# A planner's transfer engines as a resource, a stack batch in two SyncE steps, and new orders

## The chip, the cores and the metric

The kernel runs on one core of one Trainium2 chip. The metric is the device time of one execution, in microseconds (us); the number given for a kernel is the median of its runs. Engines are called PE (TensorE matmul), DVE (VectorE), ACT (ScalarE), POOL (GpSimd) and SP (SyncE, which here only issues transfers).

## The reference

Eight elements of 512 tokens x 256 features go through four blocks, each with a residual:

```python
x = x + L0_attn(layernorm(x))   # 16 heads of 16; softmax over the own and the previous segment of 64 keys,
                                # plus a linear part: states k^T v of earlier segments, weighted by decayed
                                # column sums of the full causal softmax; mixed by sigmoid(terrace_mix)
x = x + L0_ffn(layernorm(x))    # silu gate MLP 256 -> 704 -> 256, inputs and weights quantised to FP4 in blocks of 16
x = x + L1_attn(layernorm(x))   # causal attention, 16 heads, q/k/v with LoRA, ALiBi
x = x + L1_ffn(x)               # layernorm, 256 -> 1024 -> silu -> 256 with int8 weights and scales, halved
```

## The kernel before

**Stages and turns.** The work on an element is cut into five stages: 0 layernorm, q/k/v and stack of the first attention; 1 the first attention; 2 the fp4 MLP; 3 the second attention; 4 the int8 MLP. A turn works on several elements at once, each at another stage (`LAG`: stage 0 on element n + 1, stages 1 and 2 on element n, 3 on n - 1, 4 on n - 2). There are eleven turns, -1 to 9. Turns 2 to 6 have all five stages and share one order; the others fill and drain. All engines meet at the end of a turn (`wait_turn`).

**The planner.** For each turn `Steps` lists what each engine does, as steps with a duration, the steps that they come after, the PSUM banks that they take and free, and `late`, the time from the end of a step until a step on another engine can see it. Steps of one `stream` on one engine keep their order. `Turn.plan` is a list scheduler: again and again it takes the step that can start first, and among those that can start together the one of the highest `level`, the longest path behind it plus the stream's offset in the table `EARLIER`. The result is one order per engine (`self.order`), and each engine's program is written out in that order by `drive`, which moves named generators on. The planned times set the order and nothing else: on the chip, semaphores decide when a step starts, and each engine takes its steps strictly in order.

**The stack.** Scores are one matmul over a stack ST of bf16 parts of q and k (96 rows), row maxima (3 rows, 96 to 98) and ALiBi rows. ACT and DVE split q and k into three bf16 parts in PT (L1230, L1234, L1596, L1601), and SP copies them into ST: for each half of the heads `hh` and each side `x` a batch of six transfers of 128 KB (L801), preceded for layer 1, `x` = 0 by one transfer of alibi rows (L799). In the plan such a batch is the SP step `("place", L, hh, x)` of 3.3 us, late 2.6; readers wait for it through `placed`. There is one ST for both attentions: layer 1's half can only be placed when layer 0's tiles of that half are through, and the other way round. L901 and L902 are the score matmuls of `front0` and `front1`, L979 those of the tiles `P0`, L1006 of `P1`. Their maxima come in through L824 (SP, `rows`), from MXT (ACT, L1324).

**Closing an attention** (`close0`, `close1`). ACT copies the value sums from PSUM to QV (`cp`, L1364), issues the gather of the divisors, ZC <- QV, on its own queue (`zc`, L1369), DVE takes the reciprocal (`C`, L1707), SP writes ZC to DRAM (`zo`, L816), ACT reads it back spread over features (`rd`, L1376), and DVE multiplies (L1717, or L1719 and L1721). Then the output matmuls `out0`, `out1` (L1031).

**The fp4 MLP.** Per chunk of 128 tokens: gate and up matmuls (L1141), tanh on ACT (L1395), two products and ten quantising steps on DVE (L1775, L1780, L1464 to L1475), PE transposes (`hqT`, L1154) that ACT copies out (L1403, L1404), and the down matmuls (L1161).

Other transfers with a `late` in the plan: x in (`x0`, 4.0) and out (`store`, 4.0), max rows (`rows`, 2.3), the gather (`zc`, 2.8), divisors out and back (`zo` 2.6, `rd` 3.0), states to KVB (`kb`, L810, 2.6).

Of the kernel before, what the change touches and what calls it, by code (L numbers as in the profile page):

```python
# [31 lines left out]
P = 128  # L32
NC = T // P
# [28 lines left out]
PE_COLUMN = 1 / 2400  # L62
# [40 lines left out]
def banks_of(key):  # L103
# [23 lines left out]
}  # L127
# [10 lines left out]
class Steps:  # L138
# [62 lines left out]
    def begins(self, L):  # L201
        b, t = f"begin{L}", f"tok{L}"
# [5 lines left out]
        for hh in range(2):  # L208
            for x in range(2):
                key = ("qk", L, hh, x)  # L210
                self.add("PE", b, key, 1.8, [("ACT", ("hT", L))], 1)
                self.add("ACT", b, ("p1", L, hh, x), 0.6, [("PE", key)] + (self.placed(1, hh) if L == 0 else []))
                if L == 0 and x == 0:
                    self.add("DVE", b, ("qs", hh), 0.72, [("ACT", ("p1", L, hh, x)), ("PE", ("lin", hh))])
                self.add("DVE", b, ("ra", L, hh, x), 0.75, [("ACT", ("p1", L, hh, x))])
            for x in range(2):
                self.add("ACT", b, ("p2", L, hh, x), 0.6, [("DVE", ("ra", L, hh, x))])
                self.add("DVE", b, ("rb", L, hh, x), 0.72, [("ACT", ("p2", L, hh, x))], frees=("qk", L, hh, x))
                last = ("P", 0, 7 + 8 * hh) if L == 1 or 3 not in self.stages else ("P", 1, 15 + 16 * hh)
                self.add("SP", b, ("place", L, hh, x), 3.3, [("DVE", ("rb", L, hh, x)), ("PE", last)], late=2.6)  # L220
        for c in range(TOKEN_STEPS[L]):
# [5 lines left out]
    def placed(self, L, hh):  # L227
        return [("SP", ("place", L, hh, x)) for x in range(2)]

    def first_input(self):  # L230
        self.add("ACT", "x0", ("x0",), 0.6, [("PE", ("hT", 1))], late=4.0)
        self.layernorm("ln0", lambda n: [("ACT", ("x0",))] if n == 0 else [])
        self.begins(0)

    def attention(self, L):
# [4 lines left out]
        for g, (i, heads) in enumerate(SCORE_GROUPS):  # L240
            q, c, pr = tile_of(i)
            w, n = P * (c + 1), len(heads)
# [17 lines left out]
        for q in range(4):  # L260
            h = q // 2
            last = max(g for g, (i, _) in enumerate(SCORE_GROUPS) if i // 8 == q)
            parts = f"parts{L}"
# [4 lines left out]
            self.add("ACT", parts, ("mxc", L, q), 0.5, [("PE", ("mx", L, q))], frees=("mx", L, q))  # L268
            self.add("SP", parts, ("rows", L, q), 0.55, [("ACT", ("mxc", L, q))], late=2.3)
            if L == 0:  # L270
# [6 lines left out]
            for k in range(tiles):  # L277
# [3 lines left out]
                cost = 4.3 * w + 50 if L == 0 else 2 * w + 70  # L281
                self.add("PE", f"P{L}", ("P", L, i), cost * PE_COLUMN, [("SP", ("rows", L, q))], 2)
                self.add("ACT", f"P{L}", ("pe", L, i), (4 * w if L == 0 else 2 * w) * 0.83e-3 + 0.08,
# [3 lines left out]
                if L == 0 or k % 2 == 1:  # L287
# [6 lines left out]
                     + ([("DVE", ("C", 0, 1, 3))] if L == 1 else [("PE", ("lo", 2))]))  # L294
            self.add("ACT", f"close{L}", ("zc", L, q), 0.8, [("ACT", ("cp", L, q))], late=2.8)
            if q % 2 == 0:
                continue
            self.add("DVE", f"close{L}", ("C", L, h, 0), 0.56, [("ACT", ("zc", L, q))])
            if L == 0:
                self.add("DVE", f"close{L}", ("C", L, h, 1), 0.24, [("DVE", ("C", L, h, 0))])  # L300
            self.add("SP", f"close{L}", ("zo", L, h), 1.15, [("DVE", ("C", L, h, 1 - L))], late=2.6)
            self.add("ACT", f"close{L}", ("rd", L, h), 1.2, [("SP", ("zo", L, h))], late=3.0)
            self.add("DVE", f"close{L}", ("C", L, h, 2 - L), 0.75, [("ACT", ("rd", L, h))] + ([("PE", ("o", 0, NC - 1))] if L == 1 else []))
            if L == 0:
                self.add("DVE", f"close{L}", ("C", L, h, 3), 0.7, [("DVE", ("C", L, h, 2)), ("ACT", ("linc", h))])
                for m, (c, r, count) in enumerate(STATE_PIECES):
                    n = len(STATE_PIECES) * h + m
                    self.add("POOL", "keys", ("wk", n), 0.25 + 0.2 * count, [("ACT", ("wTc", q - 1)), ("ACT", ("wTc", q))]
                             + ([("PE", ("kv", *divmod(n - 2, len(STATE_PIECES))))] if n >= 2 else []))
                    self.add("PE", "kv", ("kv", h, m), 0.31, [("POOL", ("wk", n))], 1 if m == 0 else 0)  # L310
                self.add("DVE", "state", ("ks", h), 0.3, [("PE", ("kv", h, LAST_PIECE))], frees=("kv", h))
                self.add("SP", "state", ("kb", h), 2.3, [("DVE", ("ks", h)), ("PE", ("lin", h - 1))], late=2.6)
                self.add("PE", "kv", ("lin", h), 1.6, [("SP", ("kb", h))], 1)
                self.add("ACT", "lin", ("linc", h), 0.75, [("PE", ("lin", h))], frees=("lin", h))
        for c in range(NC):
            self.add("PE", f"out{L}", ("o", L, c), 0.9, [("DVE", ("C", L, 1, CLOSE_STEPS[L] - 1))], 1)
            self.add("DVE", f"out{L}", ("oa", L, c), 0.35, [("PE", ("o", L, c))] + ([("ACT", ("store",))] if L == 1 and c == 0 else []),
                     frees=("o", L, c))
# [18 lines left out]
    def mlp_int8(self):  # L337
# [8 lines left out]
        for c in range(NC):  # L346
            self.add("PE", "fc", ("z", c), 3.5, [("DVE", ("y", 7, 1))], 1)
            self.add("DVE", "fc", ("z", c, 0), 0.36, [("PE", ("z", c))], frees=("z", c))
            self.add("DVE", "fc", ("z", c, 1), 0.34, [("DVE", ("z", c, 0))])
        self.add("ACT", "store", ("store",), 0.6, [("DVE", ("z", NC - 1, 1))], late=4.0)  # L350


class Turn:
# [37 lines left out]
    def plan(self, steps):  # L391
# [4 lines left out]
        level = {s: us + earlier.get(s.stream[1], 0) for s, us in level.items()}  # L396
        self.order = {e: [] for e in ("PE", "ACT", "DVE", "POOL", "SP")}
        self.bank, self.turn_at_bank, self.had_banks, self.new_banks, self.fills = {}, {}, {}, {}, []
# [107 lines left out]
def build(nc, a, out):  # L506
# [10 lines left out]
    with ctx:  # L517
# [220 lines left out]
        with nc.Block() as block:  # L738

            @block.sync  # L740
            def _(sp):
# [33 lines left out]
                def turn(now):  # L775
# [10 lines left out]
                    def place(L):  # L786
                        for hh in range(2):
                            heads = slice(8 * hh, 8 * hh + 8)
                            done = stacked[L][hh].sem
                            for x in range(2):  # L790
# [7 lines left out]
                                if L == 1 and x == 0:  # L798
                                    sp.dma_start(ST[PARTS:ALIBI_AT, 0, heads, :], MXT[12:15, :].unsqueeze(1).to_broadcast([3, 8, T])).then_inc(done, 16)  # L799
                                for n, part in enumerate(((0, 1, 2, 0, 0, 1), (0, 1, 0, 2, 1, 0))[x]):  # L800
                                    sp.dma_start(ST[n * DH:(n + 1) * DH, x, heads, :], PT[:, hh, x, part, :]).then_inc(done, 16)  # L801

# [1190 lines left out]
```

## Time and profile before

| | |
|---|---|
| time, median of 3 runs | 1870.88 us (1870.56 to 1875.59) |
| the profiled execution, its own time | 1875.64 us |
| its span, first to last instruction | 1873.6 us |
| PE busy | 1594.4 us, 85% of the span |
| DVE busy | 1382.5 us, 74% |
| ACT busy | 880.2 us, 47% |
| POOL busy | 339.2 us, 18% |
| mean granted PE clock | 0.917 of full speed |

How to read it: busy times of different engines overlap, so their shares do not add up to one. The granted clock is the share of full speed (2.4 GHz) that PE was given while it worked. A wait of an engine is idle time in front of one of its instructions, put down to what came last. The start of each turn is marked by a small memset of DVE at L1821: -1 at 15.3 us, 0 at 46.0, 1 at 228.6, 2 at 432.4, 3 at 652.0, 4 at 866.9, 5 at 1082.5, 6 at 1300.3, 7 at 1516.2, 8 at 1718.9 and 9 at 1828.4 us. Times in the rows count from the start of the span.

### The profile page before, as it was taken

To read this page: it belongs to the slowest core of one execution; us is meant where nothing else is said; L and a number is where in the kernel's file an instruction comes from. 1 tells how busy PE (TensorE), PEld (TensorE's weight loads), DVE (VectorE), ACT (ScalarE), POOL (GpSimd) and SP (SyncE) were. 2 spreads that over 40 slices of the span, in tenths; PEclk is the share of its full clock that TensorE was granted. 3 is DMA by queue.
4 is the path that set the end of the run, shared out by engine and by line. 5 is a ranking of instruction groups with operands and counts; after the bars stand their busy time and mean duration, and the time that the engine had idled before them with its cause. 6 is when DMAs were issued, how large, how long until landed. Compare 5 with 4: busy or idle time off the path is not lost. (4 is left out here: it accounts for less than half of the span.)

```text
span 1873.6 us, 30864 instructions
## 1 busy us (share of the span) xinstructions
PE 1594.4 (85%) x10576; PEld 898.1 (48%) x10576; DVE 1382.5 (74%) x3936; ACT 880.2 (47%) x2123; POOL 339.2 (18%) x643
## 2 busy tenths in 40 slices
PE   3775787978989789988999889997899889897896
PEld 1343434444554535544464535544465445545454
DVE  6895786868858687778877787677877686687634
ACT  2651184626725276434736266352745355452341
POOL 2141022300222011310313012310213101230020
PEclk9797889988999889998999979998899989898898
DMA  9416007060334203350241403351041603300500
GB/s 202 57 42 96 12 3 95 21 75 13 53 62 55 43 7 60 56 86 13 37 72 35 61 13 59 59 72 26 16 66 38 85 13 42 59 17 10 69 31 12
DMA packets 102809, 90.94 MB, mean 49 GB/s; under 512 B 28991, under 2 KB 94959, under 8 KB 102639
## 3 DMA queue, kind: packets, MB, share of 16 engines
q1 hardware_dynamic: 83326, 67.48, 25.6%
q10 hardware_dynamic: 19328, 21.50, 4.1%
q8 instruction: 85, 1.39, 0.3%
q14 instruction: 70, 0.57, 0.1%
HBM read 26.16 MB, written 4.72 MB: 16 GB/s over the span
## 5 line engine op out<-in xcount | busy, mean ns | idle before, releaser
L901 PE MATMUL ps<-ST 111*128 111x256 bf16 (+7 forms) x1024 | 282.9, 332 | 92.0 <-DMA ST<-PT 40.6
L1285 ACT ACTIVATE E<-ps,NM 128x256 f32<-128x256 f32 (+3 forms) x512 | 258.6, 515 | 85.6 <-DVE NM L1625 43.7
L1669 DVE TENSOR_REDUCE TM<-ps 128x1 f32<-128x384 f32 (+3 forms) x384 | 215.1, 594 | 95.7 <-PE ps L902 93.1
L1618 DVE TENSOR_REDUCE BM<-ps 128x8 f32<-128x512 f32 (+2 forms) x384 | 228.0, 594 | 23.2 <-PE ps L902 21.7
L1884 POOL TENSOR_SCALAR_AFFINE_SELECT E<-E 128x512 f32<-128x512 f32 x128 | 84.8, 663 | 826.9 <-ACT E L1303 826.7
L901 PEld LDWEIGHTS ps<-ST 96*128 96x128 bf16 (+1 forms) x1024 | 105.9, 105 | 250.4 <-ACT E L1285 71.7
L902 PE MATMUL ps<-M,idb 128*128 128x128 bf16 x1024 | 219.8, 238 | 0.0
L1317 ACT ACTIVATE E<-ps 128x1024 f32<-128x1024 f32 (+3 forms) x256 | 167.2, 703 | 68.1 <-PE ps L1006 34.9
L1894 POOL TENSOR_SCALAR_AFFINE_SELECT E<-E 128x256 f32<-128x256 f32 x256 | 125.8, 499 | 397.1 <-ACT E L1317 394.6
L1141 PE MATMUL ps<-WgT,hTB 128*128 128x352 f32 x512 | 172.3, 493 | 10.9 <-ACT mlp L1404 9.3
L1141 PEld LDWEIGHTS ps<-WgT,hTB 128*128 128x128 f32 x512 | 103.8, 207 | 73.1 <-issue 17.4
L1303 ACT ACTIVATE E<-ps 128x768 f32<-128x768 f32 (+1 forms) x128 | 95.9, 756 | 86.9 <-PE ps L979 51.3
L916 PE MATMUL ps<-E,U 128*32 128x448 f32 (+3 forms) x1024 | 112.5, 513 | 21.3 <-DVE U L1639 21.1
L1172 PE MATMUL ps<-hTB,w 128*128 128x512 f32 x256 | 126.4, 623 | 4.1 <-ACT E L1303 2.3
L874 PE MATMUL ps<-hT,Wqkv 128*128 128x512 f32 x256 | 126.0, 622 | 3.7 <-ACT hT L1213 3.5
L1877 POOL TENSOR_TENSOR WV<-VP,WT 128x384 f32<-128x384 f32 (+2 forms) x112 | 82.2, 757 | 204.8 <-ACT WT L1346 142.3
L1179 PE MATMUL ps<-w,mlp 128*128 128x256 f32 x512 | 116.7, 383 | 2.3 <-DVE mlp L1802 2.1
L902 PEld LDWEIGHTS ps<-M,idb 128*128 128x128 bf16 x1024 | 109.0, 106 | 11.8 <-issue 7.3
L1006 PE MATMUL ps<-ST 111*128 111x256 bf16 (+3 forms) x512 | 101.6, 303 | 8.4 <-ACT E L1317 5.6
L1403 ACT ACTIVATE mlp<-ps 128x640 f32<-128x640 f32 x32 | 22.5, 704 | 177.3 <-PE ps L1154 164.0
L1179 PEld LDWEIGHTS ps<-w,mlp 128*128 128x128 f32 x512 | 95.2, 190 | 19.4 <-DVE mlp L1802 3.1
L1285 ACT ACTIVATION_READ_ACCUMULATOR E<-ps,NM 128x1 f32 x512 | 104.2, 203 | 0.0
(171 smaller groups left out, 2746.7 us busy)
## 6 DMA issues: line engine op xcount, KB each, us to landing
ST<-PT SPq DMA_DIRECT2D x384, 128.0 KB, 8.1
QV<-z_rows ACTq DMA_DIRECT2D x64, 128.0 KB
xn_keys<-in_x ACTq DMA_DIRECT2D x8, 512.0 KB, 4.3
xA<-in_x ACTq DMA_DIRECT2D x8, 512.0 KB, 3.9
QV<-QV SPq DMA_DIRECT2D x32, 128.0 KB, 2.1
out<-xC ACTq DMA_DIRECT2D x8, 512.0 KB, 6.7
w<-in_fc_q SPq DMA_DIRECT2D x2, 1024.0 KB
KVB<-YT SPq DMA_DIRECT2D x64, 28.0 KB, 2.1
```

The source lines that it names most:

```text
L874: mm = pe.matmul(slot(now, key), Wqkv[L][:, k, x * D + hh * P:x * D + (hh + 1) * P], hT[:, k, :], start=(k == 0), stop=(k == 1))
L901: pe.matmul(d, ST[0:K, 0, p, c * P:(c + 1) * P], ST[0:K, 1, p, 0:w], start=True, stop=False)
L902: mm = pe.matmul(d[:, c * P:w], idb[:, :], M1[:, :], start=False, stop=True)
L916: mm = pe.matmul(ps[32 * j:32 * j + 32, KW_BANK, 0:w], U[:, ring, j % 2, :], E[:, ring, j % 2, 0:w], start=(c == NC - 1), stop=(c == 0), s ...
L1141: mm = pe.matmul(slot3(now, key)[:, h, 0:FF0 // 2], hTB[:, k, c * P:(c + 1) * P], WgT[:, which, k, h * (FF0 // 2):(h + 1) * (FF0 // 2)], s ...
L1172: mm = pe.matmul(slot(now, key)[:, 0:T], w1[:, k, m * P:(m + 1) * P], hTB[:, k, :], start=(k == 0), stop=(k == 1))
L1179: mm = pe.matmul(slot(now, key)[:, 0:D], yT[:, m, c * P:(c + 1) * P], w2[:, m, :], start=(m == 0), stop=(m == 7))
L1285: ins = act.activation(E[:, i % 4, jj, 0:w], slot(now, key)[:, n * T // 2:n * T // 2 + w], ACT.Exp, bias=NM[:, i % 4, jj:jj + 1], accum_ou ...
L1317: act.activation(E1[:, i % 4, :, 0:w], slot3(now, key)[:, :, 0:w], ACT.Exp).then_inc(frees(now, key), 1)
L1618: return bm, counted(dve.tensor_reduce(bm, d.rearrange("p a (g n) -> p a g n", n=SEG), X, ALU.max))
L1669: dve.tensor_reduce(TM[:, c, positions], d, X, ALU.max, negate=True).then_inc(frees(now, key), 1)
L1894: pool.affine_select(tile, tile, [[0, 2], [1, P]], ALU.is_ge, 0.0, 0, -1).then_inc(masked[1].sem, 1)
```

## The change

The planner gets a sixth resource, "DMA". Nothing is issued from it: its order is never written out. A transfer that used to be an SP or ACT step with a long `late` is now that step with `late` 0 followed by a DMA step with a duration and a shorter `late`; readers come after the DMA step. DMA steps exclude each other in the plan. A batch of stack pieces takes 5.2 us of the resource, x in 3.4, out 2.4, a gather 0.5, divisors out 1.0 and back 1.7, states 0.6, max rows 0.2.

A batch on SP is two steps: `place` (0.6 us) with the waits and the first piece (and the alibi rows where there are some), and `more` (3.0 us) with the other five. The plan may put another SP step between them. The landing comes after `place`; no reader comes after `more`.

The table `EARLIER` has new offsets for every stream of every turn, so all orders are made anew. The semaphores and the instructions themselves stay as they are.

```diff
 EARLIER = {
...
     2: {...
-        'P0': 99, 'P1': 117, 'V0': -119, 'close0': -132, 'close1': -120, 'exp': -56, 'gate': 100, 'keys': 43,
-        'max0': 34, 'out0': 6, 'out1': -104, 'parts1': 60, 'state': 39, 'store': -116, ...
+        'P0': 85, 'P1': 39, 'V0': -66, 'close0': 13, 'close1': -136, 'exp': 43, 'gate': 25, 'keys': 153,
+        'max0': -19, 'out0': -71, 'out1': -146, 'parts1': 107, 'state': 119, 'store': 14, ...
...
-                self.add("SP", b, ("place", L, hh, x), 3.3, [("DVE", ("rb", L, hh, x)), ("PE", last)], late=2.6)
+                self.add("SP", b, ("place", L, hh, x), 0.6, [("DVE", ("rb", L, hh, x)), ("PE", last)], late=0.0)
+                self.add("DMA", b, ("land", L, hh, x), 5.2, [("SP", ("place", L, hh, x))], late=1.6)
+                self.add("SP", b, ("more", L, hh, x), 3.0)
...
     def placed(self, L, hh):
-        return [("SP", ("place", L, hh, x)) for x in range(2)]
+        return [("DMA", ("land", L, hh, x)) for x in range(2)]
...
-        self.add("ACT", "x0", ("x0",), 0.6, [("PE", ("hT", 1))], late=4.0)
-        self.layernorm("ln0", lambda n: [("ACT", ("x0",))] if n == 0 else [])
+        self.add("ACT", "x0", ("x0",), 0.6, [("PE", ("hT", 1))], late=0.0)
+        self.add("DMA", "x0", ("land", "x"), 3.4, [("ACT", ("x0",))], late=1.5)
+        self.layernorm("ln0", lambda n: [("DMA", ("land", "x"))] if n == 0 else [])
...
-            self.add("SP", parts, ("rows", L, q), 0.55, [("ACT", ("mxc", L, q))], late=2.3)
+            self.add("SP", parts, ("rows", L, q), 0.55, [("ACT", ("mxc", L, q))], late=0.0)
+            self.add("DMA", parts, ("land", L, q), 0.2, [("SP", ("rows", L, q))], late=2.1)
...
-            self.add("ACT", f"close{L}", ("zc", L, q), 0.8, [("ACT", ("cp", L, q))], late=2.8)
+            self.add("ACT", f"close{L}", ("zc", L, q), 0.8, [("ACT", ("cp", L, q))], late=0.0)
+            self.add("DMA", f"close{L}", ("gathered", L, q), 0.5, [("ACT", ("zc", L, q))], late=2.2)
...
-            self.add("DVE", f"close{L}", ("C", L, h, 0), 0.56, [("ACT", ("zc", L, q))])
+            self.add("DVE", f"close{L}", ("C", L, h, 0), 0.56, [("DMA", ("gathered", L, q))])
...
-            self.add("SP", f"close{L}", ("zo", L, h), 1.15, [("DVE", ("C", L, h, 1 - L))], late=2.6)
-            self.add("ACT", f"close{L}", ("rd", L, h), 1.2, [("SP", ("zo", L, h))], late=3.0)
+            self.add("SP", f"close{L}", ("zo", L, h), 1.15, [("DVE", ("C", L, h, 1 - L))], late=0.0)
+            self.add("DMA", f"close{L}", ("out", L, h), 1.0, [("SP", ("zo", L, h))], late=2.0)
+            self.add("ACT", f"close{L}", ("rd", L, h), 1.2, [("DMA", ("out", L, h))], late=0.0)
+            self.add("DMA", f"close{L}", ("back", L, h), 1.7, [("ACT", ("rd", L, h))], late=1.8)
...
-                self.add("SP", "state", ("kb", h), 2.3, [("DVE", ("ks", h)), ("PE", ("lin", h - 1))], late=2.6)
-                self.add("PE", "kv", ("lin", h), 1.6, [("SP", ("kb", h))], 1)
+                self.add("SP", "state", ("kb", h), 2.3, [("DVE", ("ks", h)), ("PE", ("lin", h - 1))], late=0.0)
+                self.add("DMA", "state", ("land", h), 0.6, [("SP", ("kb", h))], late=2.0)
+                self.add("PE", "kv", ("lin", h), 1.6, [("DMA", ("land", h))], 1)
...
-        self.add("ACT", "store", ("store",), 0.6, [("DVE", ("z", NC - 1, 1))], late=4.0)
+        self.add("ACT", "store", ("store",), 0.6, [("DVE", ("z", NC - 1, 1))], late=0.0)
+        self.add("DMA", "store", ("land", "out"), 2.4, [("ACT", ("store",))], late=1.5)
...
-        self.order = {e: [] for e in ("PE", "ACT", "DVE", "POOL", "SP")}
+        self.order = {e: [] for e in ("PE", "ACT", "DVE", "POOL", "SP", "DMA")}
...
                                 for n, part in enumerate(((0, 1, 2, 0, 0, 1), (0, 1, 0, 2, 1, 0))[x]):
+                                    if n == 1:
+                                        yield ("more", L, hh, x)
                                     sp.dma_start(ST[n * DH:(n + 1) * DH, x, heads, :], PT[:, hh, x, part, :]).then_inc(done, 16)
```

## Rows read from the trace of the kernel before

**Rows 1.** The page: the span, and busy time by engine.
```profile
span 1873.6 us, 30864 instructions
PE 1594.4 (85%) x10576; PEld 898.1 (48%) x10576; DVE 1382.5 (74%) x3936; ACT 880.2 (47%) x2123; POOL 339.2 (18%) x643
```

**Rows 2.** Turns 1, 3, 7: length, busy PE PEld DVE ACT POOL, clock, DMA share, GB/s.
```profile
228.60:432.40 203.80, 168.86 (x1213) 92.36 (x1212) 151.27 (x437) 102.38 (x255) 39.19 (x74) 0.90 0.33 47
652.00:866.90 214.90, 194.16 (x1317) 109.91 (x1317) 166.30 (x485) 109.01 (x265) 38.60 (x74) 0.94 0.29 47
1516.20:1718.90 202.70, 181.42 (x1276) 101.09 (x1275) 154.50 (x450) 102.14 (x248) 41.30 (x74) 0.94 0.18 32
```

**Rows 3.** Waits of PE, turn 3: in total, times, longest.
```profile
PE ps L901 <- DMA ST<-PT: 1.2, 1, 1.2
```

**Rows 4.** Waits of DVE, turns 2 to 6, a row each.
```profile
DVE ZC L1707 <- DMA ZC<-QV: 10.1, 2, 8.3
...
DVE ZC L1707 <- DMA ZC<-QV: 8.3, 2, 6.6
...
DVE ZC L1707 <- DMA ZC<-QV: 8.9, 2, 7.8
...
DVE ZC L1707 <- DMA ZC<-QV: 8.8, 2, 7.9
...
DVE ZC L1707 <- DMA ZC<-QV: 7.9, 2, 7.5
```

**Rows 5.** Timeline of SP, turn 3: start, us, what.
```profile
808.44 17.51 SPq L801 DMA_DIRECT2D ST<-PT  x24
```

**Rows 6.** Timeline of ACT, turn 3.
```profile
823.75 0.56 ACTq L1369 DMA_DIRECT2D ZC<-QV  x1
```

**Rows 7.** Timeline of DVE, turn 3, around the reciprocal.
```profile
826.92 0.89 DVE L1780 SCALAR_TENSOR_TENSOR mlp<-mlp,ps 128x704 f32<-128x704 f32 x1
834.45 0.55 DVE L1707 RECIPROCAL ZC<-ZC 64x64 f32<-64x64 f32 x1 [6.65 <-DMA ZC<-QV]
...
844.45 0.68 DVE L1717 TENSOR_TENSOR YT<-QV 128x512 f32<-128x512 f32 x1
```

**Rows 8.** Timeline of PE, the same stretch.
```profile
828.89 4.90 PE L1141 MATMUL ps<-WgT,hTB 128*128 128x352 f32 x16
...
842.42 1.51 PE L1154 MATMUL ps<-idf,mlp 128*128 128x128 f32 x6 [5.84 <-DVE mlp L1775]
843.72 6.93 PE L1141 MATMUL ps<-WgT,hTB 128*128 128x352 f32 x16
```

**Rows 9.** Busy time by stretch, ten us after the stall.
```profile
842.00:852.00 10.00, 9.58 (x26) 6.14 (x27) 9.66 (x16) 1.62 (x3) 0.00 (x0) 0.71 0.00 2
```

**Rows 10.** Timelines of ACT and DVE, turn 3: the gather with no burst.
```profile
766.86 0.57 ACTq L1369 DMA_DIRECT2D ZC<-QV  x1
...
768.70 0.55 DVE L1707 RECIPROCAL ZC<-ZC 64x64 f32<-64x64 f32 x1 [1.69 <-DMA ZC<-QV]
```

**Rows 11.** Queues from 823 to 835 us: packets, MB, share of 16 engines.
```profile
q1 hardware_dynamic: 1576, 1.43, 96.1%
q10 hardware_dynamic: 36, 0.01, 0.9%
```

**Rows 12.** Waits of PE, turns 0, 1, 7 and 8.
```profile
PE ps L901 <- DMA ST<-PT: 8.4, 1, 8.4
...
PE ps L901 <- DMA ST<-PT: 10.2, 2, 6.7
...
PE ps L901 <- DMA ST<-PT: 6.7, 1, 6.7
...
PE ps L901 <- DMA ST<-PT: 5.8, 1, 5.8
```

**Rows 13.** SP: its queue's waits in turn 3; its issues of stack pieces.
```profile
SPq L824 <- ACT MXT L1324: 53.7, 7, 17.2
...
L801 SPq DMA_DIRECT2D ST<-PT x384: 552/607/2086, 33.1 to 1762.7; - x192
```

More of the change, by code:

```diff
@@ L281, in attention @@
                 cost = 4.3 * w + 50 if L == 0 else 2 * w + 70
-                self.add("PE", f"P{L}", ("P", L, i), cost * PE_COLUMN, [("SP", ("rows", L, q))], 2)
+                self.add("PE", f"P{L}", ("P", L, i), cost * PE_COLUMN, [("DMA", ("land", L, q))], 2)
                 self.add("ACT", f"P{L}", ("pe", L, i), (4 * w if L == 0 else 2 * w) * 0.83e-3 + 0.08,
@@ L294, in attention @@
                      + ([("DVE", ("C", 0, 1, 3))] if L == 1 else [("PE", ("lo", 2))]))
-            self.add("ACT", f"close{L}", ("zc", L, q), 0.8, [("ACT", ("cp", L, q))], late=2.8)
+            self.add("ACT", f"close{L}", ("zc", L, q), 0.8, [("ACT", ("cp", L, q))], late=0.0)
+            self.add("DMA", f"close{L}", ("gathered", L, q), 0.5, [("ACT", ("zc", L, q))], late=2.2)
             if q % 2 == 0:
                 continue
-            self.add("DVE", f"close{L}", ("C", L, h, 0), 0.56, [("ACT", ("zc", L, q))])
+            self.add("DVE", f"close{L}", ("C", L, h, 0), 0.56, [("DMA", ("gathered", L, q))])
             if L == 0:
                 self.add("DVE", f"close{L}", ("C", L, h, 1), 0.24, [("DVE", ("C", L, h, 0))])
-            self.add("SP", f"close{L}", ("zo", L, h), 1.15, [("DVE", ("C", L, h, 1 - L))], late=2.6)
-            self.add("ACT", f"close{L}", ("rd", L, h), 1.2, [("SP", ("zo", L, h))], late=3.0)
-            self.add("DVE", f"close{L}", ("C", L, h, 2 - L), 0.75, [("ACT", ("rd", L, h))] + ([("PE", ("o", 0, NC - 1))] if L == 1 else []))
+            self.add("SP", f"close{L}", ("zo", L, h), 1.15, [("DVE", ("C", L, h, 1 - L))], late=0.0)
+            self.add("DMA", f"close{L}", ("out", L, h), 1.0, [("SP", ("zo", L, h))], late=2.0)
+            self.add("ACT", f"close{L}", ("rd", L, h), 1.2, [("DMA", ("out", L, h))], late=0.0)
+            self.add("DMA", f"close{L}", ("back", L, h), 1.7, [("ACT", ("rd", L, h))], late=1.8)
+            self.add("DVE", f"close{L}", ("C", L, h, 2 - L), 0.75, [("DMA", ("back", L, h))] + ([("PE", ("o", 0, NC - 1))] if L == 1 else []))
             if L == 0:
@@ L316, in attention @@
             self.add("PE", f"out{L}", ("o", L, c), 0.9, [("DVE", ("C", L, 1, CLOSE_STEPS[L] - 1))], 1)
-            self.add("DVE", f"out{L}", ("oa", L, c), 0.35, [("PE", ("o", L, c))] + ([("ACT", ("store",))] if L == 1 and c == 0 else []),
+            self.add("DVE", f"out{L}", ("oa", L, c), 0.35, [("PE", ("o", L, c))] + ([("DMA", ("land", "out"))] if L == 1 and c == 0 else []),
                      frees=("o", L, c))
```

34 rows, old and new, of the table EARLIER are left out of this document.

## The prediction

> **What bounds the kernel now.** I read the page first. The span is 1873.6 us, TensorE (PE) is busy for 1594.4 us of it, 85%, and VectorE (DVE) for 1382.5 us, 74% [rows 1]. An order of steps can only take away idle time and time lost to PE's clock, so I looked for both by turn. The five turns with all stages run from 432.4 to 1516.2 us, 1083.8 us or 216.8 us each [rows 2]. They share one order, so a stall in it is paid five times. In the second of them (652.0 to 866.9) PE is busy for 194.16 of 214.90 us: 20.7 us idle. The turn before the five has 203.80 - 168.86 = 34.9 us, the one after them 202.70 - 181.42 = 21.3 us.
>
> Next came PE's waits in that turn. The longest single one is 5.84 us, in the transposes at L1154 of the fp4 layer's hidden values, for DVE [rows 8]; the wait for stack pieces is 1.2 us [rows 3]. So little is lost in plain sight to the transfers that the plan now holds. But DVE is in order, and its own waits say more: in each of the five turns the reciprocal of the softmax divisors (L1707) waits for the gather into ZC, with a longest wait of 8.3, 6.6, 7.8, 7.9 and 7.5 us, 38.1 us in all [rows 4].
>
> The timelines of the second such turn join the two. SP issues 24 stack pieces (four batches of six) from 808.44 us for 17.51 us [rows 5]. The gather is issued on ScalarE's queue at 823.75 [rows 6]. DVE ends its multiplication at 826.92 + 0.89 = 827.8 and stands at the reciprocal until 834.45 [rows 7]. The quantising behind it was ready; it starts 6.65 us late, PE runs dry, waits 5.84 us until 842.42, and its next sixteen L1141 matmuls take 6.93 us where the same sixteen took 4.90 us before [rows 8]. The granted clock in that stretch is 0.71, so part of it ran at 1.2 instead of 2.4 GHz after PE's idle time [rows 9]. Alone, the same gather is issued at 766.86 and lets DVE go at 768.70, after 1.8 us [rows 10]. Here it takes 10.7 us (823.75 to 834.45). In between, the SP queue moved 1,576 packets and the gather's queue 36 [rows 11]. The gather waits for the burst.
>
> **The change part by part.** No instruction of computation is added or removed, and no transfer. All that changes is the order in each engine's queue.
>
> *The DMA steps.* The old plan lets the reciprocal start 2.8 us after the gather's issue, burst or no burst. The new plan has one transfer resource, on which a batch lasts 5.2 us and its landing is seen 1.6 us later. A burst from 808.44 would hold it for 4 x 5.2 = 20.8 us, until 829.2. The gather, asked for by 824.6, would come after it: 829.2 + 0.5 + 2.2 = 831.9 us. The old figures give 823.75 + 0.8 + 2.8 = 827.4 us. So the new plan should put some 4.5 us of other DVE work in front of the reciprocal, and the quantising is there to be put. It could be less: if the plan lets the gather in ahead of the fourth batch, it lands 5.2 us sooner in the plan and nothing is gained. It could be the whole 6.65 us, if the priorities move the closing away from the burst. The plan's burst is also too short: from the first issue to the gather's release there are 26.0 us, 6.5 us a batch at most. I take 4 us a turn: five turns give 20 us. The bounds are 0 and 38.1 us. The reciprocal itself has room: YT of this closing is multiplied at 844.45, 10 us after the release [rows 7], and the output matmuls come later still, so its cost when late is nothing up to some 5 us.
>
> *The clock.* The same sixteen matmuls cost 6.93 - 4.90 = 2.0 us more [rows 8]; five times 10 us. Behind the stall DVE sets the pace (it goes on without idle time to 842.3 and beyond), so I count this at 0, with 10 us as the bound.
>
> *The other turns.* PE's longest waits for stack pieces are 8.4 us (turn 0), 6.7 us of 10.2 (turn 1), 6.7 us (turn 7) and 5.8 us (turn 8), together 31.1 us with both of turn 1's [rows 12]. The old plan gives a batch 3.3 + 2.6 = 5.9 us from SP's start to its use; the new one 0.6 + 5.2 + 1.6 = 7.4 us for the first and 5.2 us more for each behind it. That brings other work before the scores that need the stack, if there is any; in the filling and draining turns there is less. I take a third, 10 us, with bounds 0 and 31.1.
>
> *A batch in two steps.* SP issues a piece in 607 ns in the median [rows 13], so six take 3.6 us against 0.6 + 3.0 in the plan: no cost by itself. The first step issues one piece (for layer 1's first batch also the alibi rows), and `more` the other five. What stands between the two on SP is queued behind nothing new, but the five pieces are queued behind it. Counted at 0; its bound is in the rivals.
>
> *All orders made anew.* The offsets in EARLIER are new for every turn, and so every queue is. What that does to waits that have no transfer in them the trace cannot show. The nearest rows are turns with other orders: without its DMA waits turn 1 has 34.9 - 10.2 = 24.7 us of PE idle time and turn 7 has 21.3 - 6.7 = 14.6, the order of the five 20.7 - 1.2 = 19.5. So an order may be 5 us better or worse; for the five turns together that is 25 us either way. I take 0, because this order lies in the middle.
>
> Sum: -20 - 10 = -30 us. The profiled execution took 1875.64 us, 2.0 us around its span and 4.8 us over the median of 1870.88. Its waits are my terms, and it becomes 1845.6; against the median that is 1841 us.
>
> The row says that a transfer of 36 packets on one queue stood behind 1,576 on another. The Trainium skill, "DMA: Bandwidth & Descriptors", section "Queues, rings and completion order", says that each transfer engine takes the queues that have work in turn, a packet at a time. By that alone the gather would slip through in roughly its own 1.8 us, and a plan that holds the engines as one serial thing would model a wait that does not exist. The same section says that the increment of a semaphore lands only after every earlier write of that engine, over all its queues, which goes with the 10.7 us. With the first sentence the sum would be 0, with the second it is as above.
>
> **The rivals.**
> *A: the transfers do not queue.* If a gather interleaves with the burst, the 38.1 us come from something else, a new order does not shorten them, and the batch of 5.2 us only pushes work back. The time stays at 1871, give or take 5. The 10.7 against 1.8 us speak against it. Chance 0.04. The rule of the Trainium skill on taking queues in turn, above, is this rival.
>
> *B: the plan sees the queue but not where it matters.* In the plan a batch that has not begun can be overtaken by a more urgent gather; on the chip SP has issued all 24 pieces by 825.95 and nothing is overtaken. If the plan puts the gather ahead of the fourth batch, the reciprocal stays where it is and so does the stall. For it speaks too that the plan spends 5.2 us where up to 6.5 are spent. The gain is 0 to 5 us, the time 1866 to 1876. Chance 0.11.
>
> *C, slower: a step gets between `place` and `more`.* The plan starts the landing after the first piece, and nothing in it makes a reader wait for `more`. If SP takes up a rows, state or inverse step in between whose trigger is late on the chip, five pieces wait with it. SP's waits at L824 are up to 17.2 us long [rows 13]. PE already waits 1.2 us for the stack in a full turn, so there is no slack and a delay d costs 5 d in the five turns. It eats the 30 us at d = 6; at d = 10 the time is 1841 + 50 = 1891. Against it: `more` is ready the moment `place` ends, so only a more urgent step that is ready too can pass. Chance 0.11.
>
> *D, slower by the reordering as such.* The new order is 5 us a turn worse elsewhere while the gain is half or less: 1871 + 25 - 15 = 1881. The front of a turn is where it would show, since scores, maxima and exponentials pass a handful of short waits there. Chance 0.17.
>
> **How the numbers follow.** My forecast of a real gain, 1841 with a range of its own of 1812 to 1864, has 0.57; A 0.04, B 0.11, C 0.11, D 0.17. About 0.3%, 5.6 us, is what a measurement of this kernel can tell from no change. Faster takes the forecast and a little of B: 0.59. Same takes A and most of B: 0.13. Slower is C and D: 0.28. The low end, 1812, is all of the five turns' 38.1 and 20 us more of the others' or the clock's; the high end, 1884, leaves out the worse half of C and a small part of D.
>
> **What would show it.** Right: the longest wait of L1707 for ZC in a full turn falls from 6.6 to 8.3 us to under 4, with quantising steps between the gather's issue and the reciprocal; PE's wait at L1154 falls with it; a full turn takes 211 to 213 us. The other turns: PE's wait for stack pieces under 21 us in sum. Rival C: another SP row between the first and the second piece of a batch, and PE's wait for ST above 5 us in a full turn. Rival D: full turns over 219 us with new waits that end on ACT or DVE at L901 or L916. A: the gather's wait stays while nothing else is in flight. I am wrong in mechanism if the turns get shorter and the ZC wait is as before.

## Result and profile after

The changed kernel takes 1816.81 us (median of 4 runs, 1812.58 to 1823.7), the kernel before beside it 1873.24 us: ratio 0.9698, 95% interval 0.9657 to 0.9739, 56 us faster. A second set of four runs, with the experiments, gave 0.9716 (0.968 to 0.9753). The forecast was 1841 us in a range of 1812 to 1884: the direction and the stall that the prediction names were right, the gain was nearly twice the 30 us that were forecast, and part of it came from a term that the forecast held at nothing.

The page of the kernel after, to be read beside [rows 1]: DVE is as busy as before, and PE has 7 us less of busy time and 56 us less of idle time.

```profile
span 1810.6 us, 30862 instructions
PE 1587.0 (88%) x10576; PEld 888.7 (49%) x10576; DVE 1381.5 (76%) x3936; ACT 883.6 (49%) x2123; POOL 338.7 (19%) x643
```

The line numbers of the kernel after are 11 higher: the score matmuls L901 are L912, the reciprocal L1707 is L1718, the YT product L1717 is L1728, L1141 is L1152 and L1154 is L1165. Turns by stretch: 0, 1, the five full ones, 7 and 8, with the columns of [rows 2].

```profile
47.30:231.90 184.60, 140.21 (x869) 79.30 (x870) 140.18 (x369) 75.30 (x210) 36.09 (x46) 0.80 0.27 47
231.90:427.10 195.20, 169.17 (x1213) 91.62 (x1214) 150.54 (x437) 102.35 (x255) 40.33 (x74) 0.92 0.33 49
427.10:633.00 205.90, 191.22 (x1317) 107.24 (x1317) 166.30 (x483) 109.66 (x265) 39.27 (x74) 0.96 0.32 50
633.00:838.50 205.50, 191.61 (x1317) 107.31 (x1318) 166.56 (x483) 109.57 (x265) 39.41 (x74) 0.96 0.32 50
838.50:1046.60 208.10, 193.84 (x1317) 108.28 (x1318) 166.35 (x483) 109.64 (x265) 39.07 (x74) 0.94 0.31 49
1046.60:1252.60 206.00, 191.40 (x1317) 107.29 (x1318) 166.32 (x483) 109.64 (x265) 39.06 (x74) 0.96 0.33 50
1252.60:1457.10 204.50, 189.59 (x1317) 107.01 (x1318) 166.15 (x485) 109.54 (x265) 39.09 (x74) 0.97 0.32 50
1457.10:1648.50 191.40, 176.11 (x1276) 100.02 (x1274) 154.17 (x450) 101.84 (x248) 40.51 (x74) 0.96 0.19 34
1648.50:1762.70 114.20, 90.55 (x496) 50.00 (x496) 57.03 (x155) 39.32 (x62) 13.07 (x32) 0.90 0.28 41
```

The five full turns take 1457.1 - 427.1 = 1030.0 us where they took 1083.8: 53.8 us less, 10.8 a turn. Turn 1 is 8.6 us shorter and turn 7 is 11.3 us shorter; turn 0 is 2.0 us longer (182.6 before), turn 8 4.7 us longer (109.5 before), and turns -1 and 9 are 1.0 and 2.7 us longer. That adds up to the 63 us between the two spans. Not all of it is the change. Turn -1 kept its offsets in the table, and turn 9 has none: its order is the same in both kernels, and a second trace of the changed kernel has 44.9 us for it (45.2 before), so its 2.7 us are no effect. Turn 7 with its old order took 197.4 to 202.7 us in the five traces that have it, and the 202.7 of the trace before is the longest of them.

The waits of DVE for the gather in turns 2 to 6, beside [rows 4]: the longest were 8.3, 6.6, 7.8, 7.9 and 7.5 us, and are 1.7, 2.0, 1.4, 2.0 and 0.8.

```profile
DVE ZC L1718 <- DMA ZC<-QV: 2.5, 2, 1.7
...
DVE ZC L1718 <- DMA ZC<-QV: 2.9, 2, 2.0
...
DVE ZC L1718 <- DMA ZC<-QV: 1.4, 1, 1.4
...
DVE ZC L1718 <- DMA ZC<-QV: 3.0, 2, 2.0
...
DVE ZC L1718 <- DMA ZC<-QV: 1.2, 2, 0.8
```

The timelines of SP, ACT and DVE in turn 3, beside [rows 5 to 7]:

```profile
782.46 23.18 SPq L812 DMA_DIRECT2D ST<-PT  x24
```

```profile
803.39 0.56 ACTq L1380 DMA_DIRECT2D ZC<-QV  x1
```

```profile
806.50 0.89 DVE L1475 TENSOR_REDUCE fs<-mlp 128x44 f32<-128x704 f32 x1
...
811.30 0.89 DVE L1483 TENSOR_TENSOR mlp<-mlp 128x704 f32<-128x704 f32 x1
813.10 0.55 DVE L1718 RECIPROCAL ZC<-ZC 64x64 f32<-64x64 f32 x1 [0.91 <-DMA ZC<-QV]
...
824.01 0.68 DVE L1728 TENSOR_TENSOR YT<-QV 128x512 f32<-128x512 f32 x1
```

The burst is still there, and the gather is still slow: 803.39 to 813.10 is 9.7 us (10.7 before). Over the five full turns it is 10.7 to 12.4 us from the gather's issue to the reciprocal before, and 9.6 to 10.2 after. Only DVE no longer stands at it. Nine of the ten quantising steps of chunk 1 (L1475 at 806.50 to L1483) come first, and the wait that is left is 0.91 us. PE's waits at L1154 for DVE over the five full turns were 34.1 us before, the row below; at L1165 the changed kernel has 0.7 us in all.

```profile
PE ps L1154 <- DVE mlp L1775: 34.1, 5, 7.5
```

### The profile page after: what moved, and what is told of

It is laid out like the page before. It is cut to its first block and busy times, and to the rows that moved or that the text cites. A ratio compares the mean times of both kernels' runs of the same rounds, so it can differ in the third digit from the quotient of the medians.

```text
span 1810.6 us, 30862 instructions
## 1 busy us (share of the span) xinstructions
PE 1587.0 (88%) x10576; PEld 888.7 (49%) x10576; DVE 1381.5 (76%) x3936; ACT 883.6 (49%) x2123; POOL 338.7 (19%) x643
## 5 line engine op out<-in xcount | busy, mean ns | idle before, releaser
L912 PE MATMUL ps<-ST 111*128 111x256 bf16 (+7 forms) x1024 | 285.4, 333 | 63.9 <-ACT E L1296 33.7
L1680 DVE TENSOR_REDUCE TM<-ps 128x1 f32<-128x384 f32 (+3 forms) x384 | 210.6, 592 | 66.4 <-PE ps L913 65.5
L912 PEld LDWEIGHTS ps<-ST 96*128 96x128 bf16 (+1 forms) x1024 | 105.4, 104 | 223.2 <-ACT E L1296 69.2
L1152 PE MATMUL ps<-WgT,hTB 128*128 128x352 f32 x512 | 166.8, 475 | 4.4 <-ACT mlp L1415 1.7
L1152 PEld LDWEIGHTS ps<-WgT,hTB 128*128 128x128 f32 x512 | 95.7, 194 | 63.4 <-issue 11.6
L1172 PE MATMUL ps<-WdT,mlp 128*128 128x256 f32 (+1 forms) x384 | 97.4, 396 | 5.2 <-ACT mlp L1415 5.2
L1032 PE MATMUL ps<-E,VP 128*32 128x512 f32 (+3 forms) x1024 | 93.8, 444 | 5.1 <-POOL E L1905 5.1
```

The lines of the kernel that those rows point to most:

```text
L912: pe.matmul(d, ST[0:K, 0, p, c * P:(c + 1) * P], ST[0:K, 1, p, 0:w], start=True, stop=False)
L1152: mm = pe.matmul(slot3(now, key)[:, h, 0:FF0 // 2], hTB[:, k, c * P:(c + 1) * P], WgT[:, which, k, h * (FF0 // 2):(h + 1) * (FF0 // 2)], s ...
L1680: dve.tensor_reduce(TM[:, c, positions], d, X, ALU.max, negate=True).then_inc(frees(now, key), 1)
```

## Experiments

### The reciprocal alone

```diff
 # kernel before, turns 2 to 6 only, on the finished order
+ o = turns[-1].order["DVE"]
+ o.remove(("close1", ("C", 1, 1, 0)))
+ o.insert(o.index(("gate", ("q2", 1, 8))) + 1, ("close1", ("C", 1, 1, 0)))
```

> The kernel before with one DVE step moved in turns 2 to 6: the reciprocal of the second attention's second half stands after nine of the ten quantising steps of chunk 1 instead of ahead of them, where the new order has it. Nothing else differs. Theory S (the stall behind the reciprocal is most of the gain in the full turns): each full turn loses its wait of 6.6 to 8.3 us and some of PE's time at the low clock, 7 to 9 us a turn, 35 to 45 us in all, ratio to the kernel before 0.976 to 0.981. Rival O (the new order is better all over, the stall is only a part of it): under 20 us, ratio over 0.989, because other waits of the old order fill in. Reader of the late divisors: YT has 10 us of room, so no new wait of PE at the output matmuls.

Measured: 1857.78 us against 1871.98, ratio 0.992 (0.9892 to 0.9948), 14 us. In the profile the full turns take 1064.1 us, 19.7 less than before, 3.9 a turn. The numbers are those of rival O, under 20 us and a ratio over 0.989, and so is its reason that another wait fills in. The 10 us of room for YT, of which the expectation speaks, were not there. Whether the stall is only a part of the gain, as O also says, this run leaves open; the run with both steps answers it. DVE in turn 3:

```profile
828.41 0.55 DVE L1711 RECIPROCAL ZC<-ZC 64x64 f32<-64x64 f32 x1 [1.26 <-DMA ZC<-QV]
...
832.58 0.18 DVE L1469 TENSOR_SCALAR fs<-fs 128x44 f32<-128x44 f32 x1
836.69 0.69 DVE L1721 TENSOR_TENSOR YT<-QV 128x512 f32<-128x512 f32 x1 [3.93 <-DMA QV<-z_rows]
```

The wait at the reciprocal went from 6.65 to 1.26 us, and a new one of 3.93 us begins 3.8 us behind its end, at the YT product; the other full turns have one of 3.8 to 4.0 us there too. Between the two lies the trip of the divisors to DRAM and back. In the old order the stall at the reciprocal had moved all of DVE's later work back and hidden that trip; with the stall gone, DVE reaches the YT step too soon. So more than half of the stall moved to the next step that depends on a transfer.

### Holding the burst

```diff
 # kernel before, place(L), turns 2 to 6
+ if L == 0 and hh == 1 and x == 0 and len(now.turn.stages) == len(LAG):
+     for s in range(2):
+         sp.wait_ge(*divisors_in[1][s].at(now, 32))
```

> The kernel before, all orders as they are, but in turns 2 to 6 SP holds the last twelve of the 24 stack pieces until the gather into ZC has landed. Theory Q (the gather waits because it is queued behind the burst): the gather lands 2 to 4 us after its issue, DVE's longest wait for it falls under 2 us, and the full turns get 5 to 8 us shorter each: 25 to 40 us, ratio 0.979 to 0.987. The pieces land later, some 8 us before the end of the turn, so PE's wait for the stack should stay under 3 us. Rival G (the gather is slow by itself or by what it reads): the wait stays at 6.6 to 8.3 us and the time at the kernel before's, within 0.3%.

Measured: 1865.03 us, ratio 0.9963 (0.9943 to 0.9983). The full turns take 1082.8 us in the profile, 1.0 us less than before. ACT's issue of the gather and DVE's two steps in turn 3:

```profile
818.63 0.56 ACTq L1372 DMA_DIRECT2D ZC<-QV  x1
```

```profile
822.60 0.54 DVE L1710 RECIPROCAL ZC<-ZC 64x64 f32<-64x64 f32 x1
...
840.65 0.69 DVE L1720 TENSOR_TENSOR YT<-QV 128x512 f32<-128x512 f32 x1 [7.97 <-DMA QV<-z_rows]
```

```profile
803.33 25.36 SPq L804 DMA_DIRECT2D ST<-PT  x24
828.73 0.61 SPq L819 DMA_DIRECT2D z_rows<-ZC  x1
```

On the queue theory Q is right: with twelve pieces held back the gather is in at 822.60 at the latest, 4.0 us after its issue instead of 10.7, and the reciprocal does not wait at all. On the time it is wrong. The divisors are ready at 823.1, but SP, in order, has the held pieces in front and issues them to DRAM at 828.73, and the YT product waits 7.97 us. This again is the stall one step later, whole this time: over the five turns DVE waits 43.9 us at YT, where it waited 44.0 us at the reciprocal before. PE's longest wait for the stack is 3.3 us, a little over what was expected.

The packets of the queues say where the gather's time goes. The first fence is the kernel before, from 823.5 to 831 and from 831 to 834.5 us; the second is this run, from 818.6 to 821.5 (q1 is SP's queue, q10 ScalarE's):

```profile
q1 hardware_dynamic: 1107, 1.01, 114.2%
...
q1 hardware_dynamic: 375, 0.34, 68.3%
q10 hardware_dynamic: 36, 0.01, 3.0%
```

```profile
q1 hardware_dynamic: 16, 0.01, 1.8%
q10 hardware_dynamic: 36, 0.01, 1.2%
```

Before, the burst moves 1,107 packets after the gather's issue and the gather none; its 36 packets all lie in the last 3.5 us, when the burst is running out. In turn 3 of the changed kernel those of the last gather move between 811 and 813.1 us, for an issue at 803.39. In this run the first half of the burst has all but landed when the gather is issued (16 packets are left), and the 36 move at once. So the gather's own packets start late, and this run compares a full burst with nearly none, not with half of one.

By the medians this kernel is 7 us faster, and the full turns of the profile have 1.0 us of it. Turns 0, 7 and 8 are 4.0, 5.3 and 1.6 us shorter, with orders and waits that were not edited. Such turns differ as much between other traces with the same order (turn 0: 178.4 to 184.6 us in six traces), so two traces cannot say where the 7 us lie. What made them stays open.

### Both steps

```diff
 # kernel before, turns 2 to 6 only, on the finished order
+ for step, before in ((("C", 1, 1, 0), ("q2", 1, 8)), (("C", 1, 1, 1), ("g", 3))):
+     o.remove(("close1", step))
+     o.insert(o.index(("gate", before)) + 1, ("close1", step))
```

> The kernel before with both DVE steps of the second attention's last closing moved in turns 2 to 6, to where the new order has them: the reciprocal after nine quantising steps of chunk 1, and the multiplication by the returned divisors (YT) behind the gate product of chunk 3 instead of one step into chunk 2's quantising. The run that moved only the reciprocal got 4 us a full turn, and its YT step then waited 3.9 us for the returned divisors. Theory S2 (one stall of 6.6 to 8.3 us, which can be taken at either step, is most of the gain in the full turns): both waits under 2 us, each full turn 7 to 10 us shorter than before, 35 to 50 us, ratio 0.973 to 0.981. Rival O2 (the rest of the gain lies in the order as a whole): no more than the 20 us of the single move, ratio 0.988 to 0.993, because the YT step now delays the output matmuls at the end of the turn.

Measured: 1837.95 us against 1867.69, ratio 0.9834 (0.9809 to 0.9859), 30 us. The full turns take 1043.8 us in the profile, 40.0 less than before, 8.0 a turn. In turn 3 the two waits are gone but for 0.42 us:

```profile
826.65 0.55 DVE L1712 RECIPROCAL ZC<-ZC 64x64 f32<-64x64 f32 x1 [0.42 <-DMA ZC<-QV]
...
837.22 0.68 DVE L1722 TENSOR_TENSOR YT<-QV 128x512 f32<-128x512 f32 x1
```

By the turns S2 is right. The ratio is just outside what was expected, and so are the waits at the reciprocal in two other full turns (2.2 and 2.5 us at the longest, where under 2 was expected). Two DVE steps out of 462 in a turn are worth 30 us by the medians. (The profiled execution of the kernel before lies 8.0 us over the median beside this run and this one's 3.4 us under its own, so the profiles show 11 us more between them than the medians do.)

### The reciprocal put back in the changed kernel

```diff
 # changed kernel, turns 2 to 6 only
+ o.remove(("close1", ("C", 1, 1, 0)))
+ o.insert(o.index(("gate", ("u2", 1))) + 1, ("close1", ("C", 1, 1, 0)))
```

> The changed kernel with the same step moved back in turns 2 to 6: the reciprocal stands right ahead of chunk 1's quantising again. Theory S: a stall of 5 to 8 us comes back in each full turn, 25 to 45 us, ratio to the kernel before 0.985 to 0.995. Rival O: the time stays within 10 us of the changed kernel's, ratio 0.970 to 0.976.

Measured: 1852.92 us, ratio 0.9888 (0.9853 to 0.9924), 36 us over the changed kernel's 1816.81. The full turns take 1065.3 us, 35.3 more than in the changed kernel, 7.1 a turn. Theory S holds; rival O, within 10 us of the changed kernel, does not. Waits of DVE and PE in turn 3:

```profile
DVE ZC L1722 <- DMA ZC<-QV: 7.7, 2, 6.7
```

```profile
PE ps L1169 <- DVE mlp L1490: 5.8, 1, 5.8
```

One step too early costs the whole stall, here 6.7 us on DVE and 5.8 us on PE, as before the change. Taking it out of the old order gave 3.9 us a turn, putting it into the new one cost 7.1: the new order has the YT step late enough, the old one has not.

### Which turns

```diff
+ NEW_TURNS = range(2, 7)       # the other run: range(1, 8)
- self.plan(Steps(stages, number))
+ self.plan((Steps if number in NEW_TURNS else OldSteps)(stages, number))   # and the table to match
```

> New orders in turns 2 to 6 only, the old ones in the filling and draining turns. By the lengths of the turns in the two traces the five full turns are worth 53.8 us: ratio 0.970 to 0.974. If turns lean on each other (a new order starts well only behind a new one), less: over 0.978.

> New orders in turns 1 to 7, old ones in -1, 0, 8 and 9. By the traces the new order gains 8.6 us in turn 1 and 11.3 in turn 7, and loses 1.0 + 2.0 + 4.7 + 2.7 us in the other four. So this should be 8 to 10 us faster than the changed kernel: 1807 us, ratio 0.962 to 0.968. Rival: the turn after a changed one gives it back (turn 8's old order with turn 7's new one), then the same as the changed kernel, 0.967 to 0.972.

> The changed kernel once more, beside the others on the same chip: 0.966 to 0.974.

Measured on one chip, against 1867.69 us of the kernel before: new orders in turns 2 to 6 give 1814.57 us, ratio 0.9722 (0.9691 to 0.9754); in turns 1 to 7, 1804.39 us, 0.9655 (0.9632 to 0.9679); the changed kernel itself 1815.37 us, 0.9716 (0.968 to 0.9753). So the full turns are worth 53 us, what their lengths said, and all other turns together nothing by the medians: new orders in turns 1 and 7 gain 10 us, and those of the rest lose 11. Leaving those four with their old order is the fastest version tried, 11 us under the changed kernel and 63 us under the one before; 8 to 10 were expected. A single trace is a poor witness here: by the two profiles turns 1 and 7 gained 19.9 us. Turns 0, 1, 7 and 8 of the run with new orders in turns 1 to 7:

```profile
45.20:227.10 181.90, 132.02 (x869) 74.92 (x870) 141.00 (x369) 74.06 (x210) 38.12 (x46) 0.83 0.32 50
227.10:422.80 195.70, 170.17 (x1213) 92.69 (x1214) 150.26 (x435) 102.11 (x255) 40.34 (x74) 0.92 0.33 49
...
1453.90:1645.80 191.90, 176.74 (x1276) 100.15 (x1276) 154.24 (x450) 101.69 (x248) 40.01 (x74) 0.96 0.19 34
1645.80:1754.40 108.60, 88.58 (x496) 48.80 (x496) 57.52 (x155) 39.51 (x62) 13.15 (x32) 0.91 0.29 43
```

Nothing shows the turns leaning on each other: in this run every turn is within 1 us of its own order's length in the trace before or after. In the run with new orders in turns 2 to 6 only, turn 0 with its old order took 178.4 us where it took 182.6, within the spread of that order.

### The plan without the queue, the offsets without the plan

```diff
 # changed kernel, Turn.plan
- done[s] = free[engine] = at + s.us
+ done[s] = at + s.us
+ if engine != "DMA":
+     free[engine] = done[s]
```

> The changed kernel, planned with the same DMA steps and the same offsets, but the DMA steps do not exclude each other. The orders of turns 1 to 8 differ for it; in the full turns the reciprocal stands after three quantising steps of chunk 1 instead of nine. Theory P (holding the transfers as one resource is what puts the steps in the right place): the wait for the gather comes back in part, 3 to 6 us a full turn, and the time is 15 to 35 us over the changed kernel's, ratio to the kernel before 0.978 to 0.989. Rival F (the offsets do it, whatever the plan says of the queue): within 0.3% of the changed kernel, ratio 0.967 to 0.973. If the offsets only fit the plan they were made with, it can also come out slower than the kernel before, with waits that have no transfer in them.

Measured: 1849.82 us, ratio 0.9879 (0.9842 to 0.9915), 33 us over the changed kernel. The full turns are 18.1 us longer together, and turn 7 is 13.7 us longer. The size is what P said, the mechanism is not: in turn 3 the gather's longest wait is 2.6 us (the first row), less than P's 3 to 6, and in turn 7 PE waits 8.5 us for DVE's maxima (the other rows; 0.9 in the changed kernel) and is busy 4.7 us longer, at a granted clock of 0.93 against 0.96. It waits for no transfer there.

```profile
DVE ZC L1720 <- DMA ZC<-QV: 4.8, 2, 2.6
```

```profile
PE ps L1019 <- DVE TM L1682: 3.2, 1, 3.2
PE ps L914 <- DVE TM L1682: 2.9, 4, 1.2
PE ps L939 <- DVE TM L1682: 2.4, 1, 2.4
```

> The kernel before, its plan without the transfer resource, but with the new table of offsets. Theory T (offsets are fitted to one plan and mean nothing in another): slower than the kernel before, by 10 us or more, ratio over 1.005, with waits spread over PE's score and maxima steps and not one large stall. Rival F (the offsets carry the gain, the transfer resource in the plan little): ratio under 0.985.

Here the edit is the table `EARLIER` of the changed kernel in the kernel before, and nothing else. Measured: 1960.92 us, ratio 1.0495 (1.0461 to 1.0528), 92 us slower than before. Theory T for the direction: the offsets are fitted to one plan. Its full turns take 1111.1 us, 27.3 more than before; turn 0 is 29.8 us longer, much of it in one wait:

```profile
PE ps L1031 <- DVE YT L1721: 22.1, 1, 22.1
```

The waits are thus not only spread, as T had it. The two runs show that the plan and its offsets belong together, more or less closely: without the exclusion of the DMA steps the new offsets still give a kernel 1.2% faster than the one before, in the old plan one 5% slower. They do not say how much of the gain plan and offsets would each bring with offsets fitted anew, so that the plan with the queue was needed for the gain is not shown; that the order it led to has it is. The plan with the queue and the old offsets was not run: the planner finds no order for the full turns; it comes to a point at which no step can be placed.

## Why the prediction was right, and where it was off

**What the range owes to luck.** The gain of 53 us on one chip is made, by the medians, of 30 for the two DVE steps, 23 for the rest of the full turns' order and nothing for the other turns, where the forecast had 20, 0 and 10. The low end of 1812 was built from the stall, the other turns and the clock alone, without a gain of the order. That 1816.81 lies above it is partly luck.

**What bounds the kernel, and the stall.** Right. The wait at the reciprocal fell from 38.1 to 7.9 us over the five turns, the quantising steps went in front of it, and PE's wait for them went with it. Both directions were tested: out of the old order, into the new one. The sign "a full turn takes 211 to 213 us" missed: it takes 204.5 to 208.1.

**The DMA steps, 20 us.** This is the term that was mis-sized. I took 4 us a turn; the order takes 5 to 7 of the wait (8.3 to 1.7 and so on), 30 us in all. The new plan put nine quantising steps in front of the reciprocal, some 6 us of work where I had worked out 4.5. By the run with both steps the stall is worth 30 us by the medians and 40 by the turns of the two profiles.

**"The reciprocal itself has room."** This step failed in its argument. I took the 10 us between the reciprocal and the YT product as slack. They were there only because the stall had held DVE up; DVE is in order and would have come to the YT step too early. With the reciprocal moved alone 3.93 us of the 6.65 came back there. The new order moved the YT step too, from chunk 2's quantising to behind the gate product of chunk 3, so the total did not suffer from my mistake.

**The clock, 0 with a bound of 10 us.** Off. PE's busy time in the five turns fell from 969.8 to 957.7 us with the same instructions, 12.1 us. The run with both DVE steps moved has 956.8 us, so all of it came with the stall and belongs to its price. Behind the old stall the granted clock was 0.71 [rows 9], between the levels of 1.2 and 2.4 GHz; some ten us behind the reciprocal in the changed kernel it is full:

```profile
823.00:833.00 10.00, 10.00 (x40) 6.17 (x39) 9.60 (x17) 2.19 (x6) 0.00 (x0) 1.00 0.01 2
```

The front of the turn looks like a second gain and is none. The third stretch of ten us in turn 3 has 0.57 before and 0.92 after, but 0.79 in a second trace of the changed kernel, and 0.86 in the run with both steps moved, whose front is the old one:

```profile
672.00:682.00 10.00, 9.62 (x76) 4.69 (x68) 8.02 (x46) 6.02 (x19) 2.67 (x6) 0.57 0.01 2
```

```profile
653.00:663.00 10.00, 8.58 (x86) 4.01 (x85) 9.55 (x52) 8.18 (x27) 3.64 (x7) 0.92 0.01 2
```

```profile
654.30:664.30 10.00, 8.93 (x80) 3.76 (x77) 8.73 (x46) 7.67 (x26) 2.65 (x6) 0.79 0.01 2
```

**The other turns, 10 us.** The waits for the stack fell from 31.1 to 14.0 us (6.4, 3.6, none and 4.0 in turns 0, 1, 7 and 8), more than the third I took. But the four turns got only 13.2 us shorter in the profiles, and by the medians the turns outside the five bring nothing. Turns 1 and 7 gave the 10 us; in turn 8 DVE's wait for the divisors coming back rose from 5.7 to 15.8 us.

**The order as such, 0 with 5 us a turn either way.** It was a gain: 53.8 - 40.0 = 14 us by the profiles and 23 by the medians lie in the full turns beyond the two steps, 3 to 5 us a turn, at the good end of the bound. None of the 14 us is clock: PE's busy time is 956.8 us with the two steps moved and 957.7 us in the changed kernel, and its idle time in the five turns falls from 87.0 to 72.3 us. PE's waits over the five turns, first with the two steps moved, then in the changed kernel:

```profile
PE ps L921 <- DVE U L1644: 16.8, 23, 1.6
PE ps L906 <- DMA ST<-PT: 7.9, 5, 2.0
PE ps L984 <- DMA ST<-MXT: 5.6, 4, 1.7
```

```profile
PE ps L1017 <- DMA ST<-MXT: 13.0, 5, 2.9
PE ps L927 <- DVE U L1650: 6.0, 8, 1.6
```

The waits for DVE's U fall by 10.8 us and those for the stack pieces vanish, 7.9 us; the waits for max rows rise by about 7. Which steps of the order cause it was not tested.

**The batch in two steps.** Counted at nothing, and it is nothing. In every turn's order `more` stands right behind its `place`, so SP issues the same batches as before, and rival C never came about. Rivals A and B fell as well: with the pieces held back the reciprocal had its divisors 4.0 us after the gather's issue at the latest, and the plan did put the gather behind the burst.

**The queues.** The reading that the gather stands behind the burst held up: none of its 36 packets moved before 831 us, 7 us after its issue, while 1,107 of the burst did. The Trainium skill, "DMA: Bandwidth & Descriptors", section "Queues, rings and completion order", says that each engine serves the queues with work in turn, packet by packet. By that alone the gather's packets would have come between those of the burst from its issue on, and for 7 us they did not; the measurement decides for this case. The same section of the Trainium skill says that a semaphore's increment lands only after the engine's earlier writes on every queue. The trace neither shows nor excludes that, but it can account for little of the 10.7 us here, as the gather's own packets moved only in the last 3.5 us. What holds the packets back is not shown.

## What to carry to other kernels

In this kernel a small transfer issued near the end of a burst on another queue landed only as the burst ran out; what stands in order behind its wait pays, on an engine that has nothing to do with transfers. Move every step of the dependent chain together: freeing the first one only sends the stall to the next, and slack that is read behind a stall is the stall's own. Offsets tuned on one model of the costs lose their worth under another (33 of the 56 us with one rule of the plan changed, all of it and more in the old plan), and each turn's order should be kept or replaced by its own measured length, over more than one trace.

## What was not expected of the hardware

The gather of 36 packets took 10.7 and 9.7 us in turn 3 beside a burst on the other queue, 1.8 us alone, and at most 4.0 us when the second half of the burst was held and 16 packets of the first were left. In the burst before the change none of its packets moved in the first 7 us after its issue, and all 36 in the next 3.5. The same kernel's full turns, with the same order, differ by up to 3.6 us (204.5 to 208.1), and the longer ones are those with the lower granted clock (0.94 against 0.97).
